# Shifted-window attention and separable convolution: the scores of a strip in one group, and values, keys, queries in that order

## The edit

The scores run as one group behind the second half of the second layer, with the window distance APART of group 1 from the others at 3 instead of 2. TensorE then makes values, keys and queries in this order (before: queries, keys, values). ScalarE copies both halves of the values and the keys before the first exponential and the queries between the first and second one; before, queries and keys came first, and the two value copies stood behind the third exponential and behind the copies of xT. In step 0 only the values move.

```diff
--- before.py
+++ after.py
@@ -52,7 +52,7 @@
 HIDDEN_BANKS, LATE_HIDDEN_BANKS = (2, 4, 1, 0, 2, 4), {2: (2, 4, 1, 0, 5, 4), 0: (2, 5, 1, 0, 2, 5)}
 WEIGHED = (5, 7)
 ROWS_OF = ((0, 0), (1, 3), (2, 2))
-APART = 2
+APART = 3
 
 LN_EPS, BN_EPS = 1e-4, 1e-3
 ROOT_C = float(C) ** 0.5
@@ -396,7 +396,7 @@
                 pe.matmul(bank[2][0:C + 1, 2 * C:3 * C], ones[:], bn_diag[:], start=True, stop=True)\
                     .then_inc(pe_set, 1)
 
-            def scores(t, half):
+            def scores(t):
 
                 if not has(t):
                     return
@@ -412,26 +412,23 @@
                                      qk[rows, w * NT:(w + 1) * NT], (k0 if HEAD_OF[g][u] == 0 else k12)[rows, at],
                                      start=True, stop=True)
 
-                if half == 0:
-
-                    pe.wait_ge(q_ready, nth(t, 2, 1))
-                    pe.wait_ge(k_copied, nth(t, 1, 0))
-                    pe.wait_ge(k0_moved, 32 * (t + 1))
-                    if t > 1:
-                        pe.wait_ge(o_ready, nth(t - 1, 1, 0))
-                    wait(pe, h_ready, nth(t - 2, 6, 3 if t == NS - 1 else 5))
-                    if t < 2:
-                        pe.wait_ge(xt_ready, nth(t + 1, 2, 1))
-                    for w in range(APART):
-                        score(1, w)
-                    for w in range(PAIRS):
-                        score(0, w)
-                        score(2, w)
-                        if w + APART < PAIRS:
-                            mm = score(1, w + APART)
-                        if w + APART == PAIRS - 1:
-                            mm.then_inc(half_scored, 1)
-                    return
+                pe.wait_ge(q_ready, nth(t, 2, 1))
+                pe.wait_ge(k_copied, nth(t, 1, 0))
+                pe.wait_ge(k0_moved, 32 * (t + 1))
+                if t > 1:
+                    pe.wait_ge(o_ready, nth(t - 1, 1, 0))
+                wait(pe, h_ready, nth(t - 2, 6, 3 if t == NS - 1 else 5))
+                if t < 2:
+                    pe.wait_ge(xt_ready, nth(t + 1, 2, 1))
+                for w in range(APART):
+                    score(1, w)
+                for w in range(PAIRS):
+                    score(0, w)
+                    score(2, w)
+                    if w + APART < PAIRS:
+                        mm = score(1, w + APART)
+                    if w + APART == PAIRS - 1:
+                        mm.then_inc(half_scored, 1)
                 for w in range(PAIRS, NWIN):
                     score(0, w)
                     score(2, w)
@@ -443,26 +440,30 @@
                     mm = score(1, w)
                 mm.then_inc(s_psum, 1)
 
-            def queries_keys(t):
-
+            def keys(t):
 
                 if not has(t + 1):
                     return
-                pe.wait_ge(xt_ready, nth(t + 1, 2, 1))
-                wait(pe, ymap_ready, nth(t - 2, 2, 0))
-                for u in range(2):
-                    pe.matmul(bank[QB[u]][:, 0:HALF], wqk[:, u, :], xT[:, u * HALF:(u + 1) * HALF],
-                              start=True, stop=True).then_inc(q_psum, 1)
                 wait(pe, ymap_ready, nth(t - 2, 2, 1))
                 for u in range(2):
                     mm = pe.matmul(bank[4][64 * u:64 * u + 64, 0:HALF], wk12[:], xT[:, u * HALF:(u + 1) * HALF],
                                    start=True, stop=True)
                 mm.then_inc(k_psum, 1)
 
+            def queries(t):
+
+                if not has(t + 1):
+                    return
+                for u in range(2):
+                    pe.matmul(bank[QB[u]][:, 0:HALF], wqk[:, u, :], xT[:, u * HALF:(u + 1) * HALF],
+                              start=True, stop=True).then_inc(q_psum, 1)
+
             def values(t, i):
 
                 if not has(t + 1):
                     return
+                if i == 0:
+                    pe.wait_ge(xt_ready, nth(t + 1, 2, 1))
                 wait(pe, x1_ready, nth(t - 1, 2, i))
                 if t == 0:
                     pe.wait_ge(v_ready[i], nth(t, 1, 0))
@@ -754,11 +755,12 @@
 
                 if t == -1:
                     pe.wait_ge(dve_set, ATTENTION_SET)
-                queries_keys(t)
+                values(t, 0)
+                values(t, 1)
+                keys(t)
+                queries(t)
                 if t == -1:
                     fold_rows()
-                values(t, 0)
-                values(t, 1)
                 if t >= NS - 1:
                     return last_steps(t, phase)
                 turn_x1(t, (0,))
@@ -772,8 +774,7 @@
                 hidden(t, range(1, 2))
                 turn_probs(t, 2)
                 if t == 0:
-                    scores(1, 0)
-                    scores(1, 1)
+                    scores(1)
                 hidden(t, range(2, MC))
                 weigh(t, phase)
                 hidden(t, range(MC, MC + 1))
@@ -781,19 +782,16 @@
                 project(t)
                 hidden(t, range(MC + 1, 2 * MC))
                 if t == NS - 2:
-                    scores(t + 1, 0)
-                    scores(t + 1, 1)
+                    scores(t + 1)
                 second_layer(t, 0)
+                raw_x1(t, 1)
+                second_layer(t, 1)
                 if t == -1:
 
                     pe.wait_ge(dve_set, WEIGHTS_SET)
                     pe.wait_ge(pool_cleared, 2)
                 if t < NS - 2 and t != 0:
-                    scores(t + 1, 0)
-                raw_x1(t, 1)
-                second_layer(t, 1)
-                if t < NS - 2 and t != 0:
-                    scores(t + 1, 1)
+                    scores(t + 1)
 
             steps(pe, step)
 
@@ -1046,22 +1044,24 @@
                 into_map(t, 1)
                 begin_sums(t)
                 if t != 0:
-                    queries(t + 1)
+                    values(t + 1, (phase + 1) % UNROLL, 0)
+                    values(t + 1, (phase + 1) % UNROLL, 1)
                     keys(t + 1)
                     exps(t + 1, 0)
+                    queries(t + 1)
                     exps(t + 1, 1)
                 else:
                     exps(1, 0)
                     exps(1, 1)
+                    values(1, 1, 0)
+                    values(1, 1, 1)
+                    keys(1)
                     queries(1)
-                    keys(1)
                 x1_turned(t + 1, 0)
                 exps(t + 1, 2)
-                values(t + 1, (phase + 1) % UNROLL, 0)
                 x1_turned(t + 1, 1)
                 x_turned(t + 1, 0)
                 x_turned(t + 1, 1)
-                values(t + 1, (phase + 1) % UNROLL, 1)
                 outputs(t + 1, (phase + 1) % UNROLL, 0)
                 outputs(t + 1, (phase + 1) % UNROLL, 1)
                 probs_turned(t + 1, 0)
```

## The program it belongs to

```python
# layer 0: Swin block, windows of 7x7, shift 3, 3 heads of 32, C = 96
xn = _layer_norm(x, ln1_g, ln1_b)
xs = jnp.roll(xn, shift=(-SHIFT, -SHIFT), axis=(1, 2))        # then cut into windows
qkv = wins @ qkv_w + qkv_b
attn = jnp.einsum('whnd,whmd->whnm', q * scale, k) + bias + mask
attn = jax.nn.softmax(attn, axis=-1)
out = jnp.einsum('whnm,whmd->whnd', attn, v)
x = shortcut + roll_back(out @ proj_w + proj_b)
y = _layer_norm(x, ln2_g, ln2_b)
x = x + jax.nn.gelu(y @ fc1_w + fc1_b) @ fc2_w + fc2_b
# layer 1: separable convolution with batch norm
y = jax.nn.relu(x)
y = conv3x3_depthwise(y) + dw_bias
y = y @ pw_kernel + pw_bias
y = y * inv + (beta - moving_mean * inv)
```

## Where the time went without the edit

| | before |
|---|---|
| time, median of 2 runs | 711.6 us (711.42 to 711.77) |
| profiled execution | 711.52 us, span 709.9 us on the slowest core |
| span of the cores | 705.0 to 709.9 us |
| granted TensorE clock | 0.988 to 0.993 |
| busy: TensorE, VectorE, ScalarE, GpSimd | 95%, 87%, 78%, 55% of the span |
| chain that ended last | TensorE 80%, issue 6%, VectorE 5%, ScalarE 4%, GpSimd 3% |
| waits of TensorE from 200 to 600 us that the trace names | "issue" 1.1 us, x1T_low 0.3 us, probT 0.2 us |

### Its profile

How to read it: one execution, slowest core, us unless ns; L and a number is a source line. 1 busy time by engine, 2 the same in 40 slices (tenths; PEclk the granted TensorE clock), 3 DMA queues, 4 the chain that set the end, 5 groups by cost and what they waited for, 6 DMA issues and landing times.

```text
span 709.9 us, 29321 instructions; the slowest of 8 cores (705.0 to 709.9 us)
## 1 busy us (share of the span) xinstructions
PE 671.4 (95%) x10432; PEld 508.0 (72%) x10432; DVE 617.7 (87%) x1636; ACT 555.9 (78%) x1131; POOL 390.1 (55%) x336
## 2 busy tenths in 40 slices
PE   4779999999999999999999999999999999989897
PEld 3467768677777777777777777777787767776676
DVE  6766488988889889988998988889999999998986
ACT  1546888788889888888898888888988878877762
POOL 2853548765565665655556556555665655445210
PEclk9968999999999999999999999999999999999999
DMA  4100001111111111111111111111111111011011
GB/s 101 31 25 21 28 19 42 47 30 48 41 43 46 31 48 46 30 47 42 43 45 32 48 46 31 48 42 43 30 47 48 32 45 42 25 30 30 7 35 62
DMA packets 18344, 28.04 MB, mean 39 GB/s; under 512 B 5196, under 2 KB 11244, under 8 KB 18204
## 3 DMA queue, kind: packets, MB, share of 16 engines
q1 hardware_dynamic: 17916, 25.47, 12.7%
q10 hardware_dynamic: 288, 0.70, 0.3%
HBM read 10.52 MB, written 9.63 MB: 28 GB/s over the span
## 4 chain that ended last, share of the span: by engine, by line
PE 80%; issue 6%; DVE 5%; ACT 4%; POOL 3%; DMA 1%; POOLq 0%; SPq 0%; ACTq 0%; DVEq 0%
PE psum L527 16%; PE psum L714 7%; PE psum L454 6%; PE psum L411 6%; PE psum L519 5%; PE psum L578 5%; PE psum L474 5%; PE psum L588 5%; PE psum L696 5%; PE psum L521 4%; PE psum L520 4%; PE psum L548 3%; PE psum L458 3%; PE psum L498 3%; PE psum L624 2%
## 5 line engine op out<-in xcount | busy, mean ns | idle before, releaser
L1230 DVE SCALAR_TENSOR_TENSOR acc<-ymap,channel_pack,acc 96x784 f32<-96x784 f32 (+3 forms) x327 | 278.1, 852 | 12.3 <-issue 0.2
L1537 POOL TENSOR_TENSOR rstd<-squares,minus_half 112x7 f32<-112x7 f32 x64 | 133.0, 2078 | 216.9 <-DVE squares L1273 216.9
L527 PE MATMUL psum<-hT,lane_pack 128*96 128x336 f32 (+1 forms) x384 | 137.0, 492 | 0.0
L893 ACT ACTIVATE hT<-psum,bfc 128x448 f32<-128x448 f32 (+1 forms) x192 | 99.6, 590 | 11.5 <-PE psum L521 11.3
L1515 POOL TENSOR_TENSOR prob<-prob,smax 128x392 f32<-128x392 f32 x94 | 82.3, 891 | 37.9 <-DVE smax L1192 35.5
L1525 POOL TENSOR_TENSOR prob<-prob,srec 128x392 f32<-128x392 f32 x96 | 82.7, 863 | 26.7 <-DVE srec L1208 23.1
L527 PEld LDWEIGHTS psum<-hT,lane_pack 128*96 128x96 f32 x384 | 59.9, 163 | 42.7 <-issue 27.2
L519 PE MATMUL psum<-x1T_high,w_high 128*128 128x448 f32 (+1 forms) x192 | 79.7, 415 | 2.9 <-DVE x1T_low L1242 2.8
L1182 DVE TENSOR_TENSOR prob<-psum,table 128x392 f32<-128x392 f32 x96 | 51.0, 560 | 30.8 <-PE psum L411 30.5
L902 ACT COPY probT<-psum 113x452 f32<-113x452 f32 x96 | 51.5, 550 | 23.2 <-PE psum L578 23.0
L411 PEld LDWEIGHTS psum<-k,qk 32*49 32x49 f32 x3072 | 41.1, 121 | 35.7 <-issue 35.6
(11 more groups left out here) (128 smaller groups left out, 1378.7 us busy)
## 6 DMA issues: line engine op xcount, KB each, us to landing
out<-o_tile SPq DMA_DIRECT2D x31, 294.0 KB, 2.8
x_in<-x SPq DMA_DIRECT2D x32, 275.6 KB
k<-qk SPq DMA_DIRECT2D x64, 49.0 KB, 1.9
ymap<-ymap SPq DMA_DIRECT2D x32, 85.5 KB, 2.1
x_in<-x SPq DMA_DIRECT2D x32, 10.5 KB
x_in<-x SPq DMA_DIRECT2D x32, 7.9 KB
channel_pack<-by_channel ACTq DMA_DIRECT2D x1, 440.5 KB, 4.0
lane_pack<-by_lane ACTq DMA_DIRECT2D x1, 245.5 KB, 5.4
```

The costliest lines, as they stand in the source:

```text
L527: return pe.matmul(y_tiles[:, first:first + n], w2[:, m, :], hT[:, m, first * PT_:(first + n) * PT_].rearrange("p (j x) -> p j x", j=n), s ...
L893: act.activation(hT[:, m, first * PT_:(first + n) * PT_], bank[hidden_bank(t, i)][:, 0:n * PT_], ACT.Gelu_apprx_tanh, bias=bfc1[:, m:m + 1 ...
L1230: last = dve.scalar_tensor_tensor(out=dst, in0=src, scalar=taps[:, i:i + 1], in1=dst, op0=ALU.mult, op1=ALU.add)
L1537: pool.tensor_tensor(b["rstd"][:], b["squares"][:], minus_half[0:PT_], ALU.pow)\
```

## On the chip

About level: a run takes 0.39% more time than it did.

| | before | after |
|---|---|---|
| time, median on the same chips | 712.2 us (31 runs) | 715.1 us (32 runs) |
| ratio | | 1.0039, 95% interval 1.0029 to 1.0050 |
| profiled execution | 711.52 us, span 709.9 us | 714.38 us, span 712.7 us |
| granted TensorE clock of the cores | 0.988 to 0.993 | 0.985 to 0.990 |
| TensorE busy | 95% | 93% |

The account below looks back on a forecast made before the run. TensorE, busy for 95% of the span, was taken to set the pace. Per strip +0.25 - 0.1 = +0.15 us, over some 29 strips +4 us, less other slack, gave 714 us, range 706 to 722.

Parts of the forecast that it names:

- The total: Whole kernel: +4 us over some 29 strips, less what other slack takes up, 714 us, range 706 to 722.
- slack that no row priced: Unspecified other slack in the kernel, expected to take up part of the +4 us; the prediction gave it no size.
- The merged group: TensorE's two score groups as one fill and drain the array once: 0.1 us less per strip, about 29 strips, 3 us.
- The fear that the scores would wait for their own first half: TensorE's scores: no product stands between them and the first half they wait on, which can take back part of the gain.
- The late exponential: ScalarE's second exponential, now behind the second query copy, was to come 0.6 us later in each strip.
- What arrives at x1T_low: Ahead of the first hidden product: about 0.15 to 0.3 us of ScalarE's delay reaches this operand, 0.25 us in the sum.
- The reason given, that the product had no slack before: First hidden product: x1T_low ended 0.15 us before it, and the only long wait there was for x1T_low.
- The net per strip: Each of some 29 strips: +0.25 us from late x1T_low, -0.1 us from one score group, +0.15 us net.
- The late probabilities: Transposed probabilities of groups 1 and 2 come up to half a microsecond later, which their slack covers.

## Review

### Why the prediction was right on the time and wrong on the way

**The main cause.** The change has two parts that cancel in the steady strips. One group of scores (with the window distance of 3) shortens the strip by 0.22 us (alone: 20.09 us instead of 20.31 us, ratio 0.9959). The order of values, keys and queries lengthens it by 0.24 us (alone: 20.55 us, ratio 1.0076). Together a strip takes 20.33 us, which makes about 0.5 us in all steady strips. What is left of the 2.8 us comes from elsewhere: two strips near the end that take 21.02 us and not 20.36 us (+1.3 us), and the fill of the pipeline and the first strip (+1.1 us).

**The total, forecast at 714 us and measured at 715.1 us: near by luck.** The forecast added up +4 us from steady strips and took off about 1.6 us for slack that no row priced. The steady strips gave 0.5 us, and 2.4 us came from two places that the forecast did not have.

**The merged group, forecast at -0.1 us per strip: right in sign, under half the size.** The prediction took the gain from the two score durations alone, 0.73 and 0.79 us. Their records shrank by 0.16 us, and the passage from the second product into the scores and out again, which is now made once and not twice, gave the rest: from the second product of the first half to the product behind the scores went from 5.84 to 5.62 us. The gain reaches the strip because in the steady strips of every kernel measured, the one before included, the first hidden product starts 0.15 us behind the end of x1T_low, and x1T_low hangs on the scores through the softmax: scores that end 0.22 us sooner bring it 0.22 us sooner. The forecast multiplied by 29 strips; about 21 became shorter, as VectorE's extra work holds those from the 23rd on. The fear that the scores would wait for their own first half did not come true.

**The late exponential, forecast at 0.6 us: right.** It came 0.57 us later, measured from the moment at which VectorE starts to add the bias to the last of the three score groups (the third bias addition). Its cause is shown, too: with only the second query copy moved behind it, it returned to its old place to the hundredth, no wait for x1T_low between 200 and 500 us was listed any more (0.05 us is left in front of the product), strips fell to 20.09 us, and the kernel took 708.6 us, 0.56% under the kernel before. One instruction in ScalarE's order was the whole steady loss. Most of the 0.57 us is that copy's own turn; the pair of copies takes 1.18 us and took 1.04 us before, so waiting for the late query product is at most about 0.14 us of it.

**What arrives at x1T_low, forecast at 0.15 to 0.3 us, with 0.25 us in the sum: right.** The first hidden product waits 0.28 us in each steady strip, and the order alone makes a strip 0.24 us longer. The reason given, that the product had no slack before, held: it had started 0.15 us behind x1T_low. The way by which the 0.57 us shrank was only in part the one named, that a copy of the values no longer stands ahead of the second copy of x1T_high. Counted from the third bias addition, VectorE's second sum of exponentials comes 0.35 us later (2.96 and 3.31 us) and the third 0.37 us (3.94 and 4.31 us): 0.22 us were taken up ahead of the second sum, where VectorE had still been busy. Only from there to x1T_low, 0.24 us later, did the earlier copy of x1T_high give 0.13 us.

**The net per strip, forecast at +0.15 us: wrong.** It is +0.02 us. The step that failed is the size of the merged group's gain, 0.1 us in the forecast and 0.22 us measured. Over 29 strips the sum said +4 us, and the steady strips gave +0.5 us.

**The late probabilities, forecast as covered by slack: right in the steady strips, but with little to spare.** No wait there was for them; the only two between 200 and 600 us, 0.8 us together, lie beyond 500 us. When VectorE made x1T_low ahead of the third sums, that small slack was gone: the wait moved to the third transposes, and the strip stayed at 20.30 us. The time rose to 719.9 us, mostly by strips from the 23rd on and by the fill.

**Not foreseen: the two strips near the end.** From the 23rd strip on VectorE has one more tap per strip (a tap is one of the nine products of the 3x3 depthwise convolution). With the merged scores these two take 0.66 us more than before, with or without the new order (the merged scores alone show it, the order alone does not). In them a tap of two rows meets GpSimd. The same instructions in the 24th strip on one core, in the kernel before, in the changed kernel, and in the kernel before with the merged scores alone:

```profile
537.57 2.61 POOL L1515 TENSOR_TENSOR prob<-prob,smax 128x392 f32<-128x392 f32 x3
...
538.58 0.88 DVE L1230 SCALAR_TENSOR_TENSOR acc<-ymap,channel_pack,acc 96x224 f32<-96x224 f32 x1
```

```profile
541.99 2.47 POOL L1515 TENSOR_TENSOR prob<-prob,smax 128x392 f32<-128x392 f32 x3
...
542.88 1.82 DVE L1230 SCALAR_TENSOR_TENSOR acc<-ymap,channel_pack,acc 96x224 f32<-96x224 f32 x1
```

```profile
535.23 2.46 POOL L1508 TENSOR_TENSOR prob<-prob,smax 128x392 f32<-128x392 f32 x3
...
536.13 1.81 DVE L1223 SCALAR_TENSOR_TENSOR acc<-ymap,channel_pack,acc 96x224 f32<-96x224 f32 x1
```

Before, the tap starts 1.01 us behind GpSimd's first subtraction and takes 0.88 us. After, it starts 0.89 us behind it, takes 1.82 us and ends at 544.70 us, 0.24 us behind the last of the three subtractions (544.46 us), while GpSimd is faster than before (2.47 us, not 2.61 us). The Trainium skill, "SBUF — State Buffer", section "SBUF: two separate sides", says that a VectorE operation with two SBUF inputs and a GpSimd operation that reads SBUF share a port pair under an exclusive lock, so that the later one blocks fully. These rows agree with a full block; here the tap waits until the third subtraction is over, and not only the second.

By the traces this tap accounts for the 0.66 us. In these strips VectorE is busy right up to the first bias addition, which therefore gains only 0.11 us from the earlier scores (10.61 us behind the table load, 10.72 us before). From there to the end of x1T_low VectorE takes 7.35 us with merged scores, in the old order and in the new one alike, and took 6.57 us before: +0.78 us, of which the tap is +0.93 us. 0.78 less 0.11 us is the lengthening of the strip, to the rounding. With the tap left out of the first of the two strips, that strip fell only by 0.25 us, to 20.77 us, because VectorE then waited 0.51 us for the second exponential, which the new order makes late. No run leaves the tap out in the old order, and why a start 0.1 us nearer to the second subtraction (0.09 us behind its start, not 0.20 us) costs the tap a whole further subtraction is open.

**Open, too: the fill.** The first table load comes 0.7 us later and the first strip is 0.4 us longer, on the quickest cores. With queries, keys and values of the first strip as before, the first scores started earlier, and on the quickest cores the first table load (56.05 us; 56.0 us before, 56.7 us after) and the first strip (20.32 us; 20.21 and 20.64 us) were nearly back. But the mean core had its first table load at 59.1 us, and the kernel took 715.8 us, 1.0011 to 1.0061 of the kernel before: a gain of 2 to 3 us lies at or beyond the end of this interval, one of 1 us inside it. The mean core does not decide it, either: with the merged scores alone, in the old order, it had its first table load at 58.0 us (57.1 us before, 57.9 us after), and with the moved query copy, in the new order, at 57.0 us. In step 0 ScalarE's copies of queries and keys changed places, too, and not only the values; no run puts that back by itself.

### What to carry to other kernels

When two parts of a change pull in opposite directions, price each by its own experiment: here -0.22 and +0.24 us hid each other behind one number, and a third order kept the first without the second. In a fixed in-order queue, do not put an instruction that can wait (the second query copy, about 0.5 us) ahead of one that starts a chain over three engines (the exponential). If a wait vanishes with its operand moved forward and the period does not, look for a sibling on the same chain, and for the common instruction ahead of both.

### What the runs showed of the hardware

One stretch of 96 small score products (32 rows by 49 columns) among full-width products, and not two stretches of 48, saved 0.22 us per strip, 0.16 us of it in the score records themselves and none of it in a wait that the profile names. The Trainium skill, "TensorEngine Tiling (Array Packing)", section "Key Properties", says that a change of the tiling mode drains the engine. The saving agrees with it, but no run here tells the drain from the wider distance of three windows, which was changed together with it.

A VectorE operation with two SBUF inputs (96x224) took 0.44 us alone. Beside a chain of three GpSimd subtractions its time depended on when it came, in the same way on all cores of all kernels. It took 0.44 us when it started 0.04 us ahead of the second subtraction. When it started 0.14 to 0.33 us behind that start, it took 0.96 down to 0.77 us and ended 0.24 us behind the end of the second subtraction, and the third took 1.00 us and not 0.85 us. When it started 0.08 to 0.14 us behind that start, it took 1.77 to 1.82 us and ended 0.24 us behind the end of the third.
